# DLRM tower on one core: another order of transposes, pair blocks and the late third layer in the last round

### Which function is being tuned?

```python
e = jnp.stack([tbl_0[ids[:, 0]], ..., tbl_25[ids[:, 25]]], axis=1)      # 2048 x 26 x 128
combined = jnp.concatenate([e, r_dense_x[:, None, :]], axis=1)          # 27 vectors
interact = jnp.einsum('bfd,bgd->bfg', combined, combined)
z = interact[:, triu_i, triu_j]                                         # 351 pairs
h = jnp.concatenate([z, r_dense_x], axis=1)
h = jnp.maximum(h @ W_top1 + b_top1, 0.0)
h = jnp.maximum(h @ W_top2 + b_top2, 0.0)
y = h @ W_top3
```

### What does the change do?

In the last round's list, all of the second tile's `samples` steps now stand together, directly behind the late second layer, and ahead of the first two blocks of pairs. The late third layer is a stage of its own: it stands behind the second block of pairs, writes its results into the bank of `gram_ps`, and has two semaphores of its own, the second of which the final store waits for. The late second layer's last evacuation on the third layer's bank counts for two, and so does its last `tower_ready`, so the counts that later steps wait for stay as they were. The last chunk's second layer takes its steps in another order: the two output blocks by turns for the first two of four input blocks, then the last two input blocks of output 0, then those of output 1.

```diff
-        LAST += (layer2s + layer3s + late[:ENDS[0]] + own(pairs[:1]) + late[ENDS[0]:ENDS[1]] + own(pairs[1:2])
-                + late[ENDS[1]:]
+        LAST += (layer2s + late + own(pairs[:2]) + of(-1, "late layer3")
                 + of(0, "layer1 step", [0], range(2)) + own(pairs[2:]) + of(0, "layer1 step", [0], range(2, M1))
                 + of(0, "layer1 step", range(1, N_P), range(M1)) + of(0, "layer1 sum", range(M1))
-                + of(0, "layer2 step", range(M1), range(M2)) + of(0, "layer2 sum", range(M2)) + own(layer3s))
+                + of(0, "layer2 step", range(M1 - 2), range(M2)))
+        for m in range(M2):
+            LAST += of(0, "layer2 step", range(M1 - 2, M1), [m])
+        LAST += of(0, "layer2 sum", range(M2)) + own(layer3s)
...
+            sp.wait_ge(late_done, 1)
+            sp.sem_inc(sp_gate)
...
-                last.then_inc(tower_ready, 1)
+                last.then_inc(tower_ready, 2 if i == CHUNKS - 2 and m == M2 - 1 else 1)
...
             def drain_layer2(i, c, m):
-                if m == 0:
+                if m == 0 or c >= M1 - 2:
...
+            def late_layer3(i):
+                tower_evacuated(i, AT_3)
+
+                pe.wait_ge(gram_evac, GRS * CHUNKS + 1)
+                for s, c in product(range(TILES_PER_CHUNK), range(M2)):
+                    last = nc.tensor.matmul(gram_ps[:, s:s + 1], hid2[:, c, s * P:(s + 1) * P], w3_sb[:, c:c + 1],
+                                            start=c == 0, stop=c == M2 - 1)
+                last.then_inc(late_ready, 1)
...
-                relu(hid2[:, m, :], tower_ps[n % 2][:, 0:NCOL], b2_sb[:, m:m + 1]).then_inc(tower_evac[n % 2], 1)
+                relu(hid2[:, m, :], tower_ps[n % 2][:, 0:NCOL], b2_sb[:, m:m + 1]).then_inc(
+                    tower_evac[n % 2], 2 if i == CHUNKS - 2 and n % 2 == AT_3 % 2 else 1)
+
+            def evac_late_layer3(i):
+                act.wait_ge(late_ready, 1)
+                copy(y_sb[:, bass.ds(i * TILES_PER_CHUNK, TILES_PER_CHUNK)],
+                     gram_ps[:, 0:TILES_PER_CHUNK]).then_inc(late_done, 1)
```

More of the change, by code:

```diff
@@ L153, in dlrm_tower @@
         gram_evac = sem("gram_evac")
+        late_ready = sem("late_ready")
+        late_done = sem("late_done")
         tower_ready = sem("tower_ready")
@@ L491, in _ @@
             stages = {"rows": transpose_rows, "gram": gram_products, "pairs": pairs_up,
-                      "layer1": layer1, "layer2": layer2, "layer3": layer3,
+                      "layer1": layer1, "layer2": layer2, "layer3": layer3, "late layer3": late_layer3,
                       "layer1 step": drain_layer1, "layer2 step": drain_layer2}
@@ L709, in _ @@
                       "layer1": evac_layer1, "layer1 sum": lambda i, m: evac_layer1(i, m, tr_ps[m // 2][:, m % 2]),
-                      "layer2": evac_layer2, "layer2 sum": evac_layer2, "layer3": evac_layer3}
+                      "layer2": evac_layer2, "layer2 sum": evac_layer2, "layer3": evac_layer3,
+                      "late layer3": evac_late_layer3}
             def take_round(i, chunks, first=False, steps=ROUND):
```

### What does the profiler show before the change?

The page is one execution under the profiler, slowest core; times in us unless marked ns, Lnnn a source line. Parts: engine busy times, 40 slices in busy tenths (PEclk is TensorE's granted clock), DMA queues, the critical chain, the costliest instruction groups (busy, mean ns, idle before and its releaser), DMA issues.

```text
span 374.8 us, 14248 instructions
## 1 busy us (share of the span) xinstructions
PE 342.5 (91%) x6320; PEld 319.1 (85%) x6320; DVE 278.3 (74%) x676; ACT 151.3 (40%) x271; POOL 247.9 (66%) x263
## 2 busy tenths in 40 slices
PE   0887977899999999999999999999999999999877
PEld 0776866889999899988999899988999899998776
DVE  4999958895679947895779948894779848863321
ACT  3454242623445252533444252523444252625312
POOL 5877777777777777777777777777777777700000
PEclk9989898999999999999999999999999999999968
DMA  6965334332224322432223322432223322200000
GB/s 223 324 219 142 99 105 107 99 69 71 54 54 115 79 61 53 115 70 68 54 59 107 88 52 60 109 85 54 58 55 114 81 59 54 70 11 3 4 0 3
DMA packets 17117, 30.97 MB, mean 83 GB/s; under 512 B 7488, under 2 KB 9152, under 8 KB 17056
## 3 DMA queue, kind: packets, MB, share of 16 engines
q0 software_dynamic: 8192, 16.79, 17.8%
q1 hardware_dynamic: 7488, 11.76, 10.5%
q10 hardware_dynamic: 1376, 1.51, 1.3%
HBM read 30.03 MB, written 0.01 MB: 80 GB/s over the span
## 4 chain that ended last, share of the span: by engine, by line
PE 83%; DVE 9%; ACT 3%; DMA 2%; issue 2%; ACTq 0%; SPq 0%
PE tr_ps L377 39%; PE gram_ps L402 13%; PE tower_ps L424 7%; PE tr_ps L388 7%; PE tower_ps L425 6%; PE tower_ps L426 6%; DVE onehot L542 4%; DVE work L559 3%; PE tower_ps L486 2%; PE tower_ps L420 2%; DMA work<-in_lookup_tbl 2%; DVE table_lo L512 2%; ACT work L617 1%; DVE w_lo L512 1%; PE tr_ps L424 1%
## 5 line engine op out<-in xcount | busy, mean ns | idle before, releaser
L351 POOL DMA_INDIRECT rows<-in_tbl,idx x256 | 247.1, 965 | 79.6 <-issue 76.5
L542 DVE TENSOR_TENSOR onehot<-ids_bc,row_no 128x1024 fp32r<-128x1024 int16 x160 | 185.6, 1214 | 23.1 <-PE tr_ps L377 19.6
L377 PE MATMUL tr_ps<-onehot,table_hi 128*128 128x256 f32 x640 | 167.7, 299 | 15.2 <-DVE table_lo L512 13.4
L377 PE MATMUL tr_ps<-onehot,table_lo 128*128 128x256 f32 x640 | 158.9, 286 | 0.0
L377 PEld LDWEIGHTS tr_ps<-onehot,table_hi 128*128 128x128 f32 x640 | 124.5, 195 | 21.0 <-issue 13.6
L377 PEld LDWEIGHTS tr_ps<-onehot,table_lo 128*128 128x128 f32 x640 | 125.0, 195 | 0.0
L617 ACT ACTIVATE vecs<-tr_ps 128x512 f32<-128x512 f32 (+2 forms) x94 | 72.4, 772 | 103.0 <-PE tr_ps L377 92.8
L402 PE MATMUL gram_ps<-vecs 128*26 128x26 f32 x4096 | 55.7, 191 | 8.0 <-ACT work L617 6.0
L402 PEld LDWEIGHTS gram_ps<-vecs 128*26 128x26 f32 x4096 | 45.1, 103 | 20.8 <-ACT work L617 7.4
L559 DVE STREAM_TRANSPOSE work<-work 128x32 f32<-128x32 f32 x416 | 52.5, 192 | 13.9 <-ACT work L617 13.9
L617 ACT ACTIVATE work<-gram_ps 128x208 f32<-128x208 f32 x64 | 34.5, 540 | 61.9 <-PE gram_ps L402 57.3
(11 more groups left out here) (55 smaller groups left out, 250.2 us busy)
## 6 DMA issues: line engine op xcount, KB each, us to landing
work<-in_lookup_tbl SPq DMA_DIRECT2D x8, 512.0 KB, 5.9
rows<-in_tbl,idx POOLq DMA_INDIRECT x256, 2.6
ids_bc<-in_lookup_ids SPq DMA_DIRECT2D x7, 384.0 KB, 4.2
ids_bc<-in_lookup_ids SPq DMA_DIRECT2D x9, 256.0 KB, 7.6
raw_w<-in_lookup_tbl SPq DMA_DIRECT2D x2, 512.0 KB, 6.6
dense_next<-in_x_cols SPq DMA_DIRECT2D x8, 128.0 KB
raw_w<-in_w_rows ACTq DMA_DIRECT2D x3, 256.0 KB
raw_w<-in_W_top ACTq DMA_DIRECT2D x2, 256.0 KB
```

What stands on the lines that cost most here:

```text
L351: pool.indirect_dma_start(out=rows[s][:, f, :], out_offset=None, in_=tables[IN_SLOT[f]][:, :], in_offset=bass.IndirectOffsetOnAxis(ap=idx[ ...
L377: last = nc.tensor.matmul(tr_ps[n % 2][:, t, 0:NCOL], part[:, 2 * p + t, d * KD + k, :], onehot[:, step % RING, k, t, :], start=first_k an ...
L542: nc.vector.tensor_tensor(onehot[:, step % RING].rearrange("p k t n -> p k (t n)"), ids_bc[:, 2 * p:2 * p + 2, :].rearrange("p t n -> p (t ...
```

### How fast was the old version?

| what | before |
|---|---|
| median of 3 runs | 373.73 us (372.96 to 375.18) |
| the profiled execution: time, span | 377.3 us, 374.8 us |
| mean granted TensorE clock, of full | 0.975 |
| PE busy | 342.5 us (91%) |
| DVE busy | 278.3 us (74%) |
| POOL busy | 247.9 us (66%) |
| ACT busy | 151.3 us (40%) |
| chain that ended last, by engine | PE 83%, DVE 9%, ACT 3%, DMA 2%, issue 2% |

### Did it help?

Run time went down by 1.0%.

The kernel takes 371.06 us after the change (median of 6 runs, 369.94 to 372.34), and 374.91 us before it (median of 6 runs, 372.96 to 376.72). The ratio is 0.9898, with a 95% interval of 0.9869 to 0.9927: about 3.8 us, or 1.0%, faster.

The account below looks back on a forecast made before the run. TensorE was taken to bound the tail. With the clock held, 1.7 + 2.8 + 0.2 was written as about 4.2 us off, 369.5; if it falls, 372.0. Predicted 369.8 us, range 368.2 to 372.5.

Parts of the forecast that it names:

- The order of the steps: Tail, ahead of the first-layer products over pairs: both blocks transposed straight after the second layer, products start 1.6 us sooner.
- the moved third layer: Tail, behind the pair transposes: takes its 1.05 us, covers the splitting of the pairs, costs nothing new.
- The clock: First-layer products in the tail: full clock instead of half saves 2.8 us on products, 0.2 on last block's transposes.
- a clock that holds: Tail after the change: clock stays full, chance 0.6, about 4.2 us off, 369.5; if it falls, 372.0.
- 30 products at half clock: First-layer products before the change: one each 0.21 us, afterwards each 0.12, costing 2.8 us.
- the third block's transposes: Last block of pairs in the tail: 0.2 us saved if the clock holds, part being in the 1.6.
- The new order of the second layer: Last second-layer steps: other order overlaps one relu, TensorE ends when it did; given 0.1 us.
- The strongest way to the other side: Tail: clock falls as before, stays low twice as long, another 6.8 us at half speed, 3.4 us more, 375.4.

### Why was the prediction right?

**The main cause.** Two effects of about the same size make the kernel faster: the new order of steps takes waits out of TensorE's way to and through the last chunk's first layer, and TensorE's clock no longer falls to half (1.2 GHz for 2.4) over the first-layer products. In the profiles the tail, from the late second layer to the last copy of results, went from 15.89 to 11.42 us. Eleven extra matmuls in TensorE's idle time in the kernel before, with no step moved, kept the clock full in the profile and brought the tail to 13.72 us: taken one after the other, the clock is worth 2.17 us of the 4.47 and the order 2.30. Over all executions these extra matmuls gave 1.9 us (ratio 0.995, 0.9923 to 0.9978) of the 3.8 us of the whole change (0.9898). A stand of 1.43 us put into the changed kernel brought half clock back and took 3.0 us in the tail.

**It is not a matter of one profile only.** The windows show only full and half clock, so twice (1 - mean granted clock) times the span is the time that an execution spent at half clock, the fill's part included. The kernel before has a mean of 12.0 us over 25 executions and 13.4 over 15 others, the changed one 8.2 over 6. The kernels between them fall in line with their profiles. Where the profile shows a full clock in the tail, the mean is 7.5 us (extra matmuls in the kernel before), 8.1 (samples together and extra matmuls) and 9.1 (the change with the old order of the second layer). Where half clock lasted 3.4 us in the tail, it is 10.0 (samples together alone) and 9.5 (the change with the stand). Where it lasted 6.8 us, it is 12.0 (third layer moved alone). The means are loose, by an estimate from their spread 0.6 us for the 25 executions and 1.2 for the 6, so the ends of this row are told apart and neighbours in it are not. If all of the 3.8 us less at half clock lay over dense work, it would be worth half of it, 1.9 us; that is an upper bound. Each kernel alone varies much: the one before from 6.7 to 18.7 us at half clock, and from 372.78 to 377.35 us in time. The Trainium skill, page "TensorE: Matmul & The Clock Gate", section on the HAM clock gate, says that the monitor behind the clock runs free of the program, so that the same kernel shows a different number of slow matmuls from run to run. These executions agree in so far as their time at half clock varies; slow matmuls were not counted in them.

**The order of the steps: right, and worth more than forecast.** The prediction took 1.6 us off the way to the first product, by making VectorE's transposes of samples one piece and putting the third layer under the split of the pairs. It measured 1.82: the moved third layer holds the chain for 0.79 us, not the 1.05 that was carried over from its old place. (The prediction counted 27 transposes of samples; there are 26, which moves nothing on the path.) Of the 1.82, 0.25 belongs to the clock, which ran at half over the second block's transposes before. What the prediction did not see is the third block: with the clock held and the samples left apart, TensorE stood 0.69 us for it, and the new order removes that too. The two moves belong together. With VectorE's transposes of samples put together alone, the third layer left where it was, the kernel took 373.55 us (ratio 0.9948) and the first product came 1.07 us sooner; with the third layer moved alone it took 373.67 us (ratio 0.997, not clear of noise) and the product came 0.1 us later. On top of the samples the move brought the remaining 0.75.

**The clock: right in kind, mis-sized, and added up wrong.** The prediction gave 0.6 to a clock that holds. It counted 30 products at half clock and priced them at 2.8 us, and gave 0.2 us to the third block's transposes. The chain of waits has 24 products at half clock; the products over pairs took 2.0 us less, and the transposes of the third block with the wait ahead of them 0.6 us less (0.84 to 0.22), together the 2.64 us. Its own terms, 1.7 + 2.8 + 0.2, make 4.7, and it wrote 4.2: a slip, which by luck went towards the measured 3.8. The tail of the one profile with the change became 4.47 us shorter. The prediction took one profile for all executions. That the measured difference, 3.8 us, is below 4.47 is inside its interval; a clock that behaves otherwise in some executions of either kernel would also give it, and this was not told apart.

**The base.** The prediction started from 373.73 us, the median of three runs; over six the kernel before takes 374.91. Of the 1.3 us between the predicted 369.8 and the measured 371.06, 1.2 is that. The predicted gain, 3.9 us, is nearly the measured 3.8, but in part by luck: the order was put at 1.7 us for the 2.3 of the profiles, the clock at 3.0 for 2.2, and the sum was short by 0.5.

**The new order of the second layer: nothing.** The prediction gave it 0.1 us. With the old order put back the tail took 11.42 us, the same.

**The strongest way to the other side** was a clock that falls and stays low twice as long as the 6.8 us before the change. No profile showed a low stretch of over 6.8 us in the tail.

**What stays open.** Each kernel has one profile, so how often the clock falls in the tail of each is not known; the sums over whole executions include the fill. The sizes of the two parts come from single profiles, and the interval of the whole gain (2.7 to 4.9 us) leaves them loose. With the third layer moved alone the tail was as long as before (15.95 us for 15.89), yet the median came out 1.2 us lower, so differences of that size between medians may be nothing. That extra matmuls keep the clock up was tried in two kernels, that a stand brings it down in one.

### What carries over to other kernels?

When a profile shows half clock over dense products, look at what TensorE did just ahead of them: filling or shortening the thin stretch was worth as much here (2.17 us) as the new order (2.30), and extra matmuls there, whose result nobody reads, are a cheap test of it. Moving work into a wait pays only if the wait is there: the same move of the third layer gave nothing before VectorE's work was regrouped, and 0.75 us after. Before two profiles are subtracted, find the same instruction ahead of the change in both, since 2.5 us of this pair's 7.1 had nothing to do with it.

### What did the runs show of the hardware?

The clock fell without any long idle time. In the kernel whose only change was that VectorE's transposes of samples stood together, TensorE had from 354.40 to 357.21 us only four transposes and eight one-column matmuls. Its longest times without work there were 0.56 us, ahead of the one-column matmuls, and 0.45 us, ahead of the first product:

```profile
357.21 0.39 PE L423 MATMUL tr_ps<-pairs_hi,w_hi 128*128 128x256 f32 x1 [0.45 <-DVE pairs_lo L511]
```

0.3 us after the products had begun again the clock went to half and stayed there 3.4 us. In the changed kernel the same twelve matmuls stood in 2.06 us, and it held. In the kernel whose only change was the late third layer's place the longest stand was 1.34 us and half clock lasted 6.8 us (358.6 to 365.4). With eleven 256-column matmuls added, in a stretch of 3.63 us, it did not fall.

A wait can hide under a slow clock. At half clock the six products between the second and the third block covered VectorE's last work; at full clock, in the kernel before with eleven extra matmuls, the same order showed a stand of 0.69 us.

Half clock ahead of the tail cost nothing that shows. In the changed kernel it lasted from 346.4 to 349.8 us, over gram products, and from VectorE's copy at 345.37 to its next transposes at 351.41 us it took 6.04 us; before, at full clock, it was 6.16 us (347.88 to 354.04).
